# Attention score matmuls: two kinds in two blocks, each behind its own wait, or interleaved over four strips behind both waits

**Profile.** The page is one execution under the profiler, slowest core; times in us unless marked ns, Lnnn a source line. Parts: engine busy times, 40 slices in busy tenths (PEclk is TensorE's granted clock), DMA queues, the critical chain, the costliest instruction groups (busy, mean ns, idle before and its releaser), DMA issues. The chain is left out here.

```text
span 1179.5 us, 25714 instructions
## 1 busy us (share of the span) xinstructions
PE 899.2 (76%) x6840; PEld 588.8 (50%) x6841; DVE 736.5 (62%) x2322; ACT 554.9 (47%) x1241; POOL 688.8 (58%) x959
## 2 busy tenths in 40 slices
PE   4577666379999999999999745564349999989884
PEld 1155544246666666666666535454225555554442
DVE  5347888536777777777777636777724444436776
ACT  6425544326566666666666515665314444432110
POOL 6257777657788788887888524777600000007885
PEclk9667876559999999999999755655569999999998
DMA  5000000043444444444444255652242222212222
GB/s 151 20 10 1 1 0 0 1 125 102 133 117 137 138 128 116 130 137 134 123 125 137 77 181 166 199 176 91 72 114 70 68 70 69 68 52 68 74 72 70
DMA packets 135349, 109.80 MB, mean 93 GB/s; under 512 B 14721, under 2 KB 126722, under 8 KB 135298
## 3 DMA queue, kind: packets, MB, share of 16 engines
q1 hardware_dynamic: 112050, 88.65, 26.2%
q10 hardware_dynamic: 19152, 12.17, 3.3%
q0 software_dynamic: 4096, 8.40, 2.5%
HBM read 29.46 MB, written 16.78 MB: 39 GB/s over the span
## 5 line engine op out<-in xcount | busy, mean ns | idle before, releaser
L757 ACT COPY second_sb<-s_ps 128x768 f32<-128x768 f32 x256 | 204.2, 798 | 119.7 <-PE s_ps L642 118.4
L708 DVE TENSOR_TENSOR prod<-s_ps,second_sb 128x768 f32<-128x768 f32 x256 | 232.9, 949 | 13.2 <-ACT second_sb L757 13.2
L1401 POOL DMA_INDIRECT f_routed<-expert_results,f_place_at x64 | 68.5, 1071 | 227.0 <-DVE f_place_at L1357 209.7
L739 POOL TENSOR_SCALAR_AFFINE_SELECT prod<-prod 128x512 f32<-128x512 f32 x256 | 162.4, 634 | 42.8 <-DVE prod L708 40.5
L700 DVE TENSOR_TENSOR rot_parts<-job_ps,rot_table 128x512 f32<-128x512 f32 x128 | 88.5, 692 | 126.2 <-PE job_ps L625 126.2
L625 PE MATMUL job_ps<-n_sb,wproj 128*128 (+1 forms) x512 | 154.8, 427 | 9.1 <-DVE rot_parts L700 8.2
L642 PE MATMUL s_ps<-queries,keys 32*128 32x256 f32 (+1 forms) x2048 | 148.1, 308 | 10.7 <-ACT second_sb L757 7.5
L642 PEld LDWEIGHTS s_ps<-queries,keys 32*128 32x128 f32 x2048 | 106.8, 190 | 84.9 <-ACT second_sb L757 69.1
L730 POOL TENSOR_TENSOR rot<-rot_parts 128x256 f32<-128x256 f32 x128 | 93.6, 731 | 63.7 <-DVE rot_parts L700 63.7
L655 PE MATMUL yT_ps<-prod,vpad 128*32 128x256 f32 (+1 forms) x2048 | 115.0, 344 | 12.7 <-POOL prod L739 12.7
L625 PEld LDWEIGHTS job_ps<-n_sb,wproj 128*128 128x128 f32 x512 | 92.2, 200 | 32.1 <-DVE rot_parts L700 13.4
(11 more groups left out here) (179 smaller groups left out, 1577.0 us busy)
## 6 DMA issues: line engine op xcount, KB each, us to landing
queries<-split SPq DMA_DIRECT2D x192, 128.0 KB, 2.4
keys<-split SPq DMA_DIRECT2D x192, 128.0 KB, 2.4
xs<-expert_rows SPq DMA_DIRECT2D x95, 64.0 KB, 1.8
expert_results<-res ACTq DMA_DIRECT2D x95, 64.0 KB, 1.6
x_sb<-in_L_attn_x SPq DMA_DIRECT2D x16, 256.0 KB, 2.8
xT<-n_sb SPq DMA_DIRECT2D x16, 256.0 KB, 2.4
yT<-n_sb SPq DMA_DIRECT2D x16, 256.0 KB, 2.4
w<-in_routed_gate SPq DMA_DIRECT2D x16, 256.0 KB
```

What stands on the lines that cost most here:

```text
L708: dve.tensor_tensor(prod[:, (k // 2) % 2, 2 * (k % 2):2 * (k % 2) + 2, 0:TRI], s1_ps[k % 2][:, :, 0:TRI], second[:, k % 2, :, :], ALU.mult ...
L739: pool.affine_select(tile, tile, pattern=[[0, 2 * J], [1, P]], compare_op=ALU.is_ge, fill=0.0, base=0, channel_multiplier=-1).then_inc(mas ...
L757: act.copy(second[:, k % 2, :, :], s2_ps[:, :, 0:TRI]).then_inc(second_out, 1)
L1401: pool.indirect_dma_start(out=routed[:, par, k * D:(k + 1) * D], out_offset=None, in_=results[:, :], in_offset=bass.IndirectOffsetOnAxis(a ...
```

**Timings so far.**

| what | value |
|---|---|
| time, median of 3 runs | 1183.43 us (1183.29 to 1183.59) |
| the profiled execution: time, span | 1181.24 us, 1179.5 us |
| mean granted TensorE clock | 0.839 |
| busy in the span: PE, DVE, POOL, ACT | 76%, 62%, 58%, 47% |
| score matmuls (L642) | 2048, 148.1 us busy |
| copies of s2 (L757) | 256, 204.2 us busy, 119.7 us idle before them |
| products (L708) | 256, 232.9 us busy, 13.2 us idle before them |
| 260 to 680 us: busy PE, DVE, POOL, ACT | 387.20, 301.18, 325.37, 258.95 of 420.00 us |

**Computes.**

```python
q1, k1 = (proj(Wq1), proj(Wk1))
q2, k2 = (proj(Wq2), proj(Wk2))
v = proj(Wv)
q1, k1 = (_apply_rotary(q1, cos, sin), _apply_rotary(k1, cos, sin))
q2, k2 = (_apply_rotary(q2, cos, sin), _apply_rotary(k2, cos, sin))
s1 = jnp.einsum('bqhd,bkhd->bhqk', q1, k1)
s2 = jnp.einsum('bqhd,bkhd->bhqk', q2, k2)
causal = jnp.tril(jnp.ones((T, T), dtype=bool))
pattern = jnp.where(causal[None, None], s1 / D * (s2 / D), 0.0)
y = jnp.einsum('bhqk,bkhd->bqhd', pattern, v).reshape(B, T, C)
return y @ Wout.T
```

**Change tried.** The two kinds' waits are both taken ahead of the eight matmuls, and the matmuls go j by j, kind 1 and then kind 0, two strips each. The signal of a kind still goes with its last matmul, which for kind 1 is now the sixth of eight and was the fourth.

```diff
             def scores(b, par, bb, k):
 
                 n = b * STEPS + k
-                for kind, bank, reused, passed_to in ((1, s2_ps, (second_out, n), s2_done), (0, s1_ps[k % 2], (prod_done, n - 1), s1_done)):
-                    wait(pe, *reused)
-                    for j in range(J):
+                wait(pe, second_out, n)
+                wait(pe, prod_done, n - 1)
+                banks = (s1_ps[k % 2], s2_ps)
+                for j in range(J):
+                    for kind in (1, 0):
                         for side in range(HALF):
                             strip = (2 * kind + side) * STRIP
-                            last = pe.matmul(bank[:, side, j * T:j * T + T - j * P], lhsT=keys[bb][strip:strip + STRIP, k, j * P:(j + 1) * P],
+                            last = pe.matmul(banks[kind][:, side, j * T:j * T + T - j * P], lhsT=keys[bb][strip:strip + STRIP, k, j * P:(j + 1) * P],
                                              rhs=queries[bb][strip:strip + STRIP, k, j * P:T], start=True, stop=True)
-                    last.then_inc(passed_to, 1)
+                        if j == J - 1:
+                            last.then_inc((s1_done, s2_done)[kind], 1)
```

**After the run.** Run time went up by 0.61%.

The changed kernel takes 1187.91 us (median of 8 runs, 1186.37 to 1191.96) against 1180.93 us before (8 runs), a ratio of 1.0061 with a 95% interval of 1.0043 to 1.0080: slower by 0.6%. The time lies inside the range, but 0.6% is beyond "within 0.2%", which I had thought likeliest.

What follows compares the result with a forecast made beforehand. The prediction took a loop through VectorE to set the attention's period, though TensorE looks full. Its one loss, 0.01 us x 96 or about +1 us, with no gain from the turns, gave 1184.3 us, range 1181.8 to 1189.0.

Steps and rivals of the forecast that it cites:

- within 0.2%: Whole kernel: time stays within 0.2% of that before; chance 0.60, against 0.10 for faster and 0.30 for slower.
- the loop which sets the period: Attention stage: two steps take 3.15 us, set by a loop through VectorE although TensorE looks full.
- the eight score matmuls, all behind the wait, cost what the four of one kind did: Attention, TensorE: from the wait's end to the job, 0.39 us for eight matmuls against 0.38 for four.
- the turns over the strips: Attention score matmuls: the kinds already share the strips kind by kind, so alternating finds nothing to fill.
- the later copy of the second scores: Attention, ScalarE: copy comes later but has room; next scores at 510.50 or 510.49, slack used up, not exceeded.
- 0.01 us for each of 96 waits: Attention, steps 0, 4 and 6 of each batch: loss of 0.01 us per wait for the product, about 1 us.
- the 1 us foreseen: Whole kernel: the predicted sum, +1 us, from 0.01 us x 96 in the attention.
- The count: Attention: the wait for the product comes at steps 0, 4 and 6 of each batch, some 96 times.
- The strongest way to slower: Attention: kind 1 ends later, so copy, next scores and values push the loop 0.08 us x 96, 8 us, 1191 us.

**Why the prediction was wrong on "no change", though its range held.**

The main cause of the slowdown is that the wait for VectorE's product, the one that ends last, moved off the first weight load of the score matmuls onto a sequencer instruction of its own. Behind it the matmuls start 146 ns after the product's end instead of 54 ns, at two steps of every batch, on the loop that sets the period of the attention. Adding one wait that is already satisfied to the unchanged kernel, with nothing else of the change, produced the same delay of 147 ns and a period of two steps of 3.244 us instead of 3.153 (the changed kernel: 3.250). That kernel was 0.64% slower; an estimated 5 us of its loss is this delay, and 2.9 us lie in another stage (below).

Point by point:

- That the loop which sets the period runs through the projection job, rot_parts, the first product of a pair and the wait for it was right. The period went up by 0.097 us (3.153 to 3.250), nearly the 0.092 us that this wait got longer.
- That the eight score matmuls, all behind the wait, cost what the four of one kind did was right: from the first of them to the job it is 0.38 us in both kernels. So the turns over the strips gained nothing, and they cost nothing: with both waits ahead and the matmuls kind by kind the period was 3.257 us, with the turns and each kind's wait at its own matmul 3.154.
- That the later copy of the second scores fits its slack was right. The next scores start 1.44 us behind those of the even step; and with the copy about 0.2 us later but one wait for each matmul, the kernel took 1.0012 of the time before (1.0000 to 1.0024).
- The step that failed is one that the prediction did not write as a step: it took the scores to start 0.05 us behind the product's end after the change as before it, and so put the loss at 0.01 us for each of 96 waits, 1 us in all. Two waits in front of one matmul are not two conditions of it. The compiler left one on the weight load and gave the other an instruction ahead of it, and at steps 4 and 6 this was the wrong one. The term should have been 0.097 us at two steps a batch, 0.195 us a batch. The start of the attention's products, batch by batch, runs from 0.5 us ahead of the kernel before to 5.8 us behind it, at the third batch from the end: 6.3 us, where the medians of the whole kernel differ by 7.0. With the product's wait put back on the weight load and everything else of the change left in, the attention took 0.9 us more than before, which is the 1 us foreseen.
- The count was off too: of the three waits a batch, step 0 lost nothing, since its product's wait stayed on the weight load (54 ns).
- The strongest way to slower was given as 0.08 us for each of 96 late copies, 8 us. That this size comes close is luck, as the mechanism is not the one: the copy is late in kernels that lose nothing or 0.9 us in the attention.
- That the range held is luck as well. It was laid round 1183.43 us, the median of the first three runs of the kernel before; the median of its eight is 1180.93. A range as wide above that ends at 1186.5 us, and the changed kernel took 1187.91.
- In the profiled execution the end of the attention adds to the loss. TensorE's granted clock falls from its upper level (2.4 GHz) to the lower (1.2 GHz) shortly ahead of the end: the window of 664 to 670 us has 0.50 before and 0.61 after, while the work is 6 us later, so more of it runs at the lower level. From the first product of the last but one batch to that of the last it takes 15.46 us instead of 13.40. That is this execution; its size differs between runs.

What stays open: with the copy's wait apart, which puts the product's wait back on the weight load, all eight matmuls still behind both waits, the attention took 429.4 us instead of 437.3 (428.4 before), but the whole kernel was still 0.53% slower (0.36 to 0.69). In that trace 2.9 us lie in the expert stage (the matmuls with the experts' weights, long after the attention), in a delay of one TensorE instruction in each pass of its loop; with eight more instructions ahead of that loop the delay stood at another place in the pass, and the kernel was 0.47% slower (0.29 to 0.66). Counted in the order of the program, the two late instructions lie within three of one place, which points to the place and not to the work, but two placements do not prove it. So a repair of the attention alone was shown, a whole kernel as fast as before with both waits ahead was not, and what makes the delay in the expert stage was not found. The changed kernel itself has only 0.5 us more there, so this is not what slowed it.

**What to carry to other kernels.**

Before moving a wait in front of work that has a wait already, look at what will carry each of them: where one instruction gets two, the wait that ends last should be the one left on it, and in this compiled loop neither the order in the source nor a swap of the two secured that. A separate instruction for the wait that is satisfied early did. When a repair shows in its stage but not in the total, compare the other stages: in three of these kernels a loop that no edit had touched took about 3 us more.

**What the runs showed of the hardware that I had not expected.**

- A wait on a sequencer instruction ahead of a weight load starts the matmul 131 ns (on a register addition) to 147 ns (on an instruction of its own) behind the end of the work waited for; on the weight load itself 54 to 55 ns.
- In TensorE's expert loop one instruction came about 0.19 us late in each pass with a program 90 or 91 instructions longer, and eight more instructions moved the late one to another place of the pass. The changed kernel, whose program is longer too, lost only 0.5 us there.
- Four score matmuls on four strips start together, whether the program has them kind by kind or in turns, so the turns give nothing. In the kernel before, kind 1's second halves (128 columns) stand ahead of kind 0's first halves (256 columns) in the program; yet where nothing waits, the first four to start are all 256 columns wide, as the view of their line for 507.3 to 507.45 us shows, so kind 0's first halves started ahead of kind 1's second:

```profile
L642 PE MATMUL s_ps<-queries,keys x4: 377/380/381, 507.3 to 507.4; 32*128 32x256 f32 x4
```
